# Second copies of rounded theta and phi by VectorE from SBUF, numerator products one block later, three of four late transposed pieces on VectorE

**Profile.** One profiled execution on the slowest core, in us unless ns is written; L12 is line 12 of the kernel. 1 busy time (PEld: TensorE's weight loads), 2 busy tenths in 40 slices (PEclk: granted clock), 3 DMA queues, 4 the chain that ended last, 5 costly groups with the idle time before them and its releaser, 6 DMA issues.

```text
span 659.0 us, 10308 instructions
## 1 busy us (share of the span) xinstructions
PE 591.7 (90%) x3708; PEld 479.5 (73%) x3708; DVE 437.9 (66%) x1077; ACT 287.1 (44%) x526; POOL 109.4 (17%) x108
## 2 busy tenths in 40 slices
PE   4886989988989889897998789999999999999994
PEld 2443773867837678466775679998898988898894
DVE  2775666786657876669514746774758778777846
ACT  4255565356553574623654230002544444545441
POOL 3200500006000041000300000001713413422400
PEclk9588899998999989999999989997999999999998
DMA  6403000030000000000330037860000000000001
GB/s 187 179 2 127 1 1 1 1 128 0 0 0 0 0 1 0 1 1 0 127 133 1 0 117 259 281 237 0 1 1 33 1 32 32 0 32 32 0 33 64
DMA packets 11303, 33.75 MB, mean 51 GB/s; under 512 B 2012, under 2 KB 4735, under 8 KB 10248
## 3 DMA queue, kind: packets, MB, share of 16 engines
q1 hardware_dynamic: 10168, 33.11, 14.1%
q10 hardware_dynamic: 1104, 0.23, 0.2%
HBM read 29.14 MB, written 4.19 MB: 51 GB/s over the span
## 4 chain that ended last, share of the span: by engine, by line
PE 74%; DVE 11%; ACT 9%; issue 4%; DMA 1%; DVEq 0%; ACTq 0%; POOL 0%
PE ps L1169 25%; PE ps L1476 11%; PE ps L1452 9%; PE ps L1411 4%; PE ps L1159 4%; PE ps L1196 3%; PE ps L1275 2%; PE ps L1209 2%; PE ps L1218 2%; ACT phi_stack L448 2%; PE ps L1232 1%; DVE res L1017 1%; PE ps L1266 1%; DVE qk L853 1%; ACT theta_stack L448 1%
## 5 line engine op out<-in xcount | busy, mean ns | idle before, releaser
L582 ACT ACTIVATE h_hi<-ps,b_now 128x512 fp32r<-128x512 f32 x64 | 43.9, 686 | 84.8 <-PE ps L1169 84.6
L1076 DVE TENSOR_TENSOR h_lo<-h_f,h_hi 128x512 fp32r<-128x512 f32 x64 | 46.1, 721 | 51.8 <-ACT h_f L585 51.8
L1476 PE MATMUL ps<-w_hi,h_hi 128*128 128x256 f32 x256 | 72.3, 282 | 0.3 <-issue 0.3
L1476 PE MATMUL ps<-w_lo,h_hi 128*128 128x256 f32 x256 | 72.4, 283 | 0.0
L1476 PE MATMUL ps<-w_hi,h_lo 128*128 128x256 f32 x256 | 72.4, 283 | 0.0
L399 POOL TENSOR_TENSOR xb<-xc,b_now 128x256 f32<-128x256 f32 x32 | 36.1, 1156 | 167.9 <-DVE xc L930 98.7
L1452 PE MATMUL ps<-gate_pick,tv_ring 128*128 128x128 f32 x512 | 59.1, 280 | 0.9 <-DVE idle L917 0.9
L1452 PEld LDWEIGHTS ps<-gate_pick,tv_ring 128*128 128x128 f32 x512 | 58.9, 196 | 0.9 <-DVE idle L917 0.9
L1169 PE MATMUL ps<-xc_hi,w_hi 128*128 128x512 f32 x128 | 53.1, 415 | 2.4 <-DVE xc_lo L980 2.3
L718 DVE TENSOR_REDUCE neg_halves<-ps 128x1 f32<-128x512 f32 x64 | 40.0, 683 | 21.0 <-PE ps L1196 21.0
L1476 PEld LDWEIGHTS ps<-w_hi,h_hi 128*128 128x128 f32 x256 | 48.8, 191 | 3.5 <-issue 0.7
(11 more groups left out here) (217 smaller groups left out, 1284.9 us busy)
## 6 DMA issues: line engine op xcount, KB each, us to landing
tv_ring<-in_L_ffn_tv_W_dram SPq DMA_DIRECT2D x16, 1024.0 KB, 5.0
xin<-in_x_dram SPq DMA_DIRECT2D x4, 1024.0 KB, 5.0
t<-in_x_dram SPq DMA_DIRECT2D x4, 1024.0 KB, 7.0
out_dram<-res SPq DMA_DIRECT2D x7, 512.0 KB, 2.7
w_rows<-in_L_ffn_W_dram SPq DMA_DIRECT2D x2, 1024.0 KB
stage<-in_L_attn_W_qkv_dram SPq DMA_DIRECT2D x1, 768.0 KB
out_dram<-xc SPq DMA_DIRECT2D x2, 256.0 KB, 2.3
stage<-in_L_attn_W_proj_dram SPq DMA_DIRECT2D x1, 256.0 KB
```

The costliest lines, as they stand in the source:

```text
L582: nc.scalar.activation(h_hi[:, j, :], ps[:, j % 2, :], ACT.Relu, bias=b1_now[:, half, j:j + 1])
L1076: nc.vector.tensor_tensor(h_lo[:, j, :], h_f32[:, j % 2, :], h_hi[:, j, :].bitcast(F32), ALU.subtract).then_inc(h_split, 1)
L1476: last = mm(ps[:, 4 + 2 * half + i // 2, (i % 2) * C:(i % 2 + 1) * C], hs[:, j, tok], ws[:, j, :], start=(j == 0 and k == 0 and i % 2 == 0 ...
```

**Old kernel.**

| what | value |
|---|---|
| median of three runs | 659.62 us |
| profiled execution, its own time | 660.71 us |
| profiled execution, span | 659.0 us |
| TensorE matmul busy | 591.7 us (90%) |
| VectorE busy | 437.9 us (66%) |
| ScalarE busy | 287.1 us (44%) |
| GpSimd busy | 109.4 us (17%) |
| mean granted TensorE clock | 0.953 |
| chain that ended last | PE 74%, DVE 11%, ACT 9%, issue 4%, DMA 1% |

**Task.**

```python
# stage 1: non-local block, per batch (n = 1024 tokens, F = 32)
theta = xf @ W_theta + b_theta
phi = xf @ W_phi + b_phi
g = xf @ W_g + b_g
attn = softmax(einsum('bnf,bmf->bnm', theta, phi), axis=-1)
x = x + (einsum('bnm,bmf->bnf', attn, g) @ W_out + b_out)
# stage 2: linear attention with 8 heads on layernorm(t), t the tokens of x
q, k, v = sigmoid(q), sigmoid(k), v / V_DIV
sink_incoming = 1 / (((q + EPS) * (k_sum + EPS)).sum(-1) + EPS)      # and source_outgoing alike, from q_sum
conserved_sink = ((q + EPS) * ((k * source_outgoing).sum(2) + EPS)).sum(-1) + EPS
conserved_source = clip(((k + EPS) * ((q * sink_incoming).sum(2) + EPS)).sum(-1) + EPS, -1, 1)
kv = einsum('bhnd,bhne->bhde', k, v * softmax(conserved_source) * n)
t = t + (q @ kv * sink_incoming * sigmoid(conserved_sink)) @ W_proj.T + b_proj
# stage 3: feed-forward block with merged expert weights and layernorm
```

**Patch.** ScalarE writes each rounded theta and phi once, and VectorE makes the second copy from SBUF, after each residue; the semaphores count accordingly, so a projection half is three pieces on ScalarE instead of five and is no longer cut in two around the rounding of xn2. Of the four late pieces of transposed qk ScalarE takes one and VectorE three, where it was two and two. The numerator products of two tiles come behind tile m = 3, 5, 7 instead of 2, 4, 6, the last ones behind the block as before, and VectorE's sums of numerators are placed later among its small steps of stage 2.

```diff
--- before.py
+++ after.py
@@ -261,7 +261,7 @@
         T_BANKS = (5, 6, 4, 7)
         DOT_BANKS = (4, 6)
         TOK_BANKS = (6, 4)
-        T_ACT = 6
+        T_ACT = 5
         LAG = 2
         SCORE_TILES = TILES - 2
         SMALL_A = 7
@@ -437,15 +437,12 @@
                     nc.scalar.activation(dst[:, c, half * HALF:(half + 1) * HALF], ps[:, first + n, :],
                                          ACT.Copy).then_inc(done, 1)
 
-            def projection(n, i, pieces=range(5)):
+            def projection(n, i):
 
                 half = slice(i * HALF, (i + 1) * HALF)
                 act.wait_ge(proj_ready, n * 2 + i + 1)
-                for k in pieces:
-                    rows, to, dst = ((G_ROWS, G_ROWS, g_t), (THETA_ROWS, THETA_ROWS, theta_stack),
-                                     (THETA_ROWS, PHI_ROWS, theta_stack), (PHI_ROWS, PHI_ROWS, phi_stack),
-                                     (PHI_ROWS, G_ROWS, phi_stack))[k]
-                    ins = nc.scalar.activation(dst[to, half], ps[rows, i, :], ACT.Identity, bias=bias_tpg[rows, 0:1])
+                for rows, dst in ((G_ROWS, g_t), (THETA_ROWS, theta_stack), (PHI_ROWS, phi_stack)):
+                    ins = nc.scalar.activation(dst[rows, half], ps[rows, i, :], ACT.Identity, bias=bias_tpg[rows, 0:1])
                     if dst is not g_t:
                         ins.then_inc(stack_hi, 1)
 
@@ -499,8 +496,7 @@
                         if t >= HT:
                             transposed_qk(b, 0, t - HT)
                 if two:
-                    for g in range(2):
-                        transposed_qk(b, 1, g)
+                    transposed_qk(b, 1, 0)
                 if not two:
                     for i in range(4):
                         round_weights(i)
@@ -546,10 +542,9 @@
                         next_transposed(f, 0, range(4))
                     layer_std(std, mean_var, mv2_ready, std2_ready, b + 1)
                     if ahead:
-                        projection(f, 0, range(3))
+                        projection(f, 0)
                     round_transposed(xn_hi, xn2_t_ready, xn2_hi, 4, b)
                     if ahead:
-                        projection(f, 0, range(3, 5))
                         projection(f, 1)
 
                     for i in range(4):
@@ -660,7 +655,7 @@
             def partner_sums(b):
 
                 dve.wait_ge(qkt_act, b * T_ACT + T_ACT)
-                dve.wait_ge(qkt_dve, b * 2 + 2)
+                dve.wait_ge(qkt_dve, b * 3 + 3)
                 step2(nc.vector.scalar_tensor_tensor(out=sums[:], in0=half_sums[:, :, 0], scalar=EPS_FLOW - N * EPS_FLOW,
                                                      in1=half_sums[:, :, 1], op0=ALU.add, op1=ALU.add))
                 stepped(dve_step2, b)
@@ -704,12 +699,13 @@
 
                 for i in range(4):
                     half = slice(i // 2 * HALF, (i // 2 + 1) * HALF)
-                    stack, rows, residue = ((theta_stack, THETA_ROWS, slice(2 * FB, 3 * FB)),
-                                            (phi_stack, PHI_ROWS, slice(0, FB)))[i % 2]
-                    dve.wait_ge(stack_hi, n * 8 + 2 * i + 2)
+                    stack, rows, residue, copy = ((theta_stack, THETA_ROWS, slice(2 * FB, 3 * FB), slice(FB, 2 * FB)),
+                                                  (phi_stack, PHI_ROWS, slice(0, FB), slice(2 * FB, 3 * FB)))[i % 2]
+                    dve.wait_ge(stack_hi, n * 4 + i + 1)
                     nc.vector.scalar_tensor_tensor(out=stack[residue, half], in0=ps[rows, i // 2, :],
                                                    scalar=bias_tpg[rows, 0:1], in1=stack[rows, half].bitcast(F32),
                                                    op0=ALU.add, op1=ALU.subtract).then_inc(stack_lo, 1)
+                    nc.vector.tensor_copy(stack[copy, half], stack[rows, half]).then_inc(stack_lo, 1)
                 dve.wait_ge(gt_ready, n + 1)
                 nc.vector.tensor_copy(g_tok[:], ps[:, 3, 0:TILES * FB].rearrange("p (t f) -> p t f", f=FB)).then_inc(g_ready, 1)
 
@@ -798,28 +794,26 @@
                     small_weights()
                     sum_numerators(n, [7])
                 if two:
-                    for g in range(2, CHUNKS):
+                    for g in range(1, CHUNKS):
                         transposed_qk(b, g)
                     partner_sums(b)
+                    transposed_dots(b, 0)
                     if one:
                         sum_numerators(n, [1])
-                    transposed_dots(b, 0)
-                    if one:
-                        sum_numerators(n, [2])
                     dve.wait_ge(dots_tok, b * 2 + 1)
                     nc.vector.reciprocal(sink_source[:, :, 0:GROUPS].rearrange("p t (g j) -> p t g j", j=4),
                                          by_tile(ps[:, TOK_BANKS[0]:TOK_BANKS[0] + 2, :])).then_inc(sink_ready, 1)
-
                     if one:
-                        sum_numerators(n, [3])
+                        sum_numerators(n, [2])
+
                     dve.wait_ge(wsum_ready, b + 1)
                     nc.vector.tensor_tensor(weighted[:], ps[:, 4, :], head_pick[:].rearrange("p g d -> p (g d)"),
                                             ALU.mult).then_inc(wsum_masked, 1)
                     if one:
-                        sum_numerators(n, [4])
+                        sum_numerators(n, [3])
                     partner_weighted(b)
                     if one:
-                        sum_numerators(n, [5])
+                        sum_numerators(n, [4, 5])
                     transposed_dots(b, 1)
                     if one:
                         sum_numerators(n, [6, 7])
@@ -1189,7 +1183,7 @@
             def scores(n, u):
 
                 if u == 0:
-                    pe.wait_ge(stack_lo, n * 4 + 4)
+                    pe.wait_ge(stack_lo, n * 8 + 8)
                 if u >= 3:
                     pe.wait_ge(max_done, n * 2 * TILES + u - 2)
                 t, half = u // 2, u % 2
@@ -1220,7 +1214,7 @@
                            stop=True).then_inc(st_ready, 1)
                     if m in between:
                         between[m]()
-                    if m >= 2 and m % 2 == 0:
+                    if m >= 3 and m % 2:
                         weighted_values(m // 2 - 1)
                 weighted_values(TILES // 2 - 1).then_inc(av_ready, 1)
 
@@ -1309,7 +1303,7 @@
                     for i in range(2):
                         projection(0, i)
                 if one:
-                    pe.wait_ge(stack_hi, n * 8 + 8)
+                    pe.wait_ge(stack_hi, n * 4 + 4)
                 if two:
                     transposes(xn1, xn1_ready, TILES, xn1_t_ready, range(4, 8), b, free=gh_done)
                 if one:
```

**After the run.** Run time went up by 1.2%.

The changed kernel takes 666.84 us (median of four runs, 666.31 to 667.3), against 659.0 us of the kernel before (median of four, 656.74 to 662.0): a ratio of 1.0116, 95% interval 1.0073 to 1.0158. It is 1.2% slower; the forecast was 652.2 us. The profiled executions have spans of 665.5 us after and 659.0 us before.

What follows compares the result with a forecast made beforehand. The prediction took a single chain hopping between engines as the bound, not any busy total. Its terms, 6.4 + 1.3 + 1.5 + 2.4 - 3.9 - 0.3 = 7.4 us, took 659.6 us to 652.2 us, range 647.5 to 656.8.

Steps and rivals of the forecast that it cites:

- the price of a copy: VectorE between its last residue and the scores: each 512-element second copy estimated at 0.35 to 0.65 us, taken as 0.5 us.
- strongest case against itself: Copies cost 0.75 us, scores wait 2.3 us in three blocks, numerator products lose 1 us in four: 663 us; slower, chance 0.03.
- 1.3 us in three blocks, 3.9 us: Loss before the scores: four VectorE copies, 2.0 us against 0.7 us free, cost 1.3 us in three blocks, 3.9 us.
- 0.7 us of free time: VectorE between its last residue, started at 160.15, and the scores, started at 161.56: only 0.7 us free for four copies.
- the end of a pass: Batch end: four copies leave ScalarE, 2.8 us, about 2.2 us counting against TensorE's idle time; three ends gain 6.4 us.
- The start of the kernel: At the very start VectorE's share of the copies overlaps ScalarE's, a gain of about 1.3 us.
- the softmax block: Gains from later numerator products, 2.4 us, and one transposed piece fewer on ScalarE, 1.5 us.
- later numerator products: One block later they fill the 1.02 us wait but uncover part of a reciprocal's wait: 0.6 us in four blocks, 2.4 us.
- third transposed piece on VectorE: One piece fewer on ScalarE starts the table load 0.7 us earlier, 0.5 us kept in three blocks: gain 1.5 us.
- one piece, forecast at 0.3 us: In the last batch the extra transposed piece on VectorE costs 0.3 us.

**Why the prediction was wrong.**

The prediction forecast 652.2 us, faster by 7.4 us; the kernel became slower by 7.8 us, 666.84 against 659.0 us.

**The main cause.** VectorE's new copies read SBUF and write SBUF, and such a copy did not run while GpSimd was in one of its two long additions to t (4.6 us each), which start at the same point of the pass, when the normalization is done. Copies of 0.42 us became 1.70 and 3.87 us, in another pass 4.47 us; in three passes VectorE lost about 13.4 us so (what five long copies took above 0.42 us each). With GpSimd's additions put behind the copies by one wait, and nothing else altered, every copy took 0.42 us and the kernel 647.18 us, 19.7 us less. With the copies made from PSUM instead, the additions left in place, every one took 0.74 us and the kernel 650.37 us. The Trainium skill says this in "SBUF — State Buffer", section "Who interferes with whom": VectorE and GpSimd share a pair of SBUF ports, which a copy in a two-port mode or a GpSimd instruction holds for its whole length, and the other "fully blocks"; a VectorE instruction with at most one SBUF input outside those modes does not contend. The traces agree: the copies waited to about 0.3 us past an addition's end, while the residues (theta and phi less their rounded values), with one input from PSUM and one from SBUF, took 0.74 us beside the same additions.

**The step that failed: the price of a copy.** The prediction put each of VectorE's second copies at 0.5 us (0.35 to 0.65 us, from the pace of the normalization, 2.67 us for eight pieces of 256 elements) and held 0.7 us in front of the scores for free, so 1.3 us for the four copies of a pass. Alone a copy of 32x512 does take 0.42 us, inside that range. What it didn't ask is which other engine is at work at that moment: the trace of the kernel before shows GpSimd's additions at 154.58 and 159.11, right over the residues from 157.82 on, behind each of which a copy was to come:

```profile
154.58 4.57 POOL L384 TENSOR_TENSOR t<-t,b_proj_all 128x2048 f32<-128x2048 f32 x1
157.82 0.74 DVE L710 SCALAR_TENSOR_TENSOR theta_stack<-ps,bias_tpg,theta_stack 32x512 fp32r<-32x512 f32 x1
159.11 4.63 POOL L376 TENSOR_TENSOR t<-t,b_out_all 128x2048 f32<-128x2048 f32 x1
```

Its own strongest case against itself put 0.75 us on a copy. The term "1.3 us in three blocks, 3.9 us" measured 15.2 us from the normalization to the first maximum.

The 0.7 us of free time was not there either. With the additions put behind the copies this stretch took 10.8 us in the two full passes, and 9.1 us with the copies left on ScalarE, both at a granted clock of 1.00 up to the scores; the difference of 1.7 us is four copies of 0.42 us, none of them hidden. Against the kernel before, with its 10.3 us, that looks like only 0.5 us, because TensorE ran a part of this stretch at the lower clock there.

**What it had no term for: the clock.** TensorE stood idle 6.17 us in front of the first scores (5.32 and 6.08 us in the two other passes), and then had a granted clock of 0.51 (the level of 1.2 GHz) for 4.8 us, in which a product took 0.63 instead of 0.40 us. In the three passes that is 5.1 us between the first maximum and the mask rows. With the additions behind the copies the wait was 1.44 us, the clock stayed at 1.00, and this stretch took 17.65 us as before the change.

The kernel before has such a time at the lower clock too, at the end of a pass: behind 2.20 us of idle time its sixteen transposes of the normalized tokens took 3.31 us, where the changed kernel, with no such wait, took twice 1.09 us. That gain of about 1.1 us in each of the two full passes lies inside the 15.2 us and hides a part of what the copies cost. A wait does not always bring it: with the copies left on ScalarE TensorE waited 2.19 us at the same place, and its clock stayed at 1.00. Why the two differ is open. The stretch from the normalization to the scores, first in the kernel before and then with the copies left on ScalarE (from:to, length, busy us and count of PE, PEld, DVE, ACT and POOL, granted clock, DMA share, GB/s):

```profile
151.70:161.50 9.80, 8.38 (x48) 7.37 (x49) 8.82 (x17) 6.18 (x12) 7.67 (x5) 0.83 0.00 0
...
147.80:157.00 9.20, 7.50 (x50) 6.45 (x51) 8.67 (x18) 6.40 (x13) 6.99 (x5) 1.00 0.00 0
```

**Right: the end of a pass.** That ScalarE's four fewer copies would shorten the end of three passes by 6.4 us, with TensorE's 2.20 us of idle time as the bound (three times 2.20 would be 6.6), measured 6.0 us (1.4, 2.3 and 2.3). With the copies left on ScalarE the last two of these gains are gone, and with the copies alone they are there. The start of the kernel, where VectorE's copies overlap ScalarE's work, was forecast to gain 1.3 us and gained 1.5 us.

**Right in direction, mis-sized: the softmax block.** The later numerator products (2.4 us) and the third transposed piece on VectorE (1.5 us) were put at 3.9 us together and gained 9.1 us between the mask rows and the reciprocal of the denominators; with the copies back on ScalarE the whole kernel took 649.89 us, 8.2 us less than before. For the products the prediction counted only the wait of 1.02 us in front of the last of them. Its strongest case for the other side, in which these products lose 1 us a block, did not come; by its own terms, the others left as forecast, that case adds up to 665.0 us and not to the 663 us that it gives. Stretches of this block, the kernel before and then the changed one (from:to, length, busy us and count of PE, PEld, DVE, ACT and POOL, granted clock, DMA share, GB/s):

```profile
179.40:207.20 27.80, 24.37 (x176) 12.72 (x175) 17.09 (x23) 14.51 (x30) 0.00 (x0) 1.00 0.00 0
```

```profile
182.70:207.90 25.20, 23.31 (x176) 13.02 (x175) 17.63 (x25) 13.82 (x27) 0.00 (x0) 1.00 0.00 0
```

TensorE's idle time fell from 3.43 to 1.89 us and its busy time for the same 176 instructions by 1.06 us. In the changed kernel the exponentials start 3.2 us behind the mask rows instead of 3.9 us (186.11 after 182.91, against 183.52 after 179.65), which is the piece that left ScalarE. The other 1.9 us of such a pass are put down to the later products and the moved sums, since batch 0, in which no piece moves, gained 1.5 us too; the two parts were not run apart.

**Left open.** The last pass and stage 3 took 2.9 us more in the profile after; nothing there was changed but one piece, forecast at 0.3 us. In the last pass the granted clock was 0.83 in one stretch of 10 us where it had been 1.00 before. With the additions put behind the copies these two parts together took only 0.6 us more than before the change, and with the copies from PSUM 0.4 us less, so it is not taken for a lasting cost.

**What to carry to other kernels.**

Before work is moved to VectorE as an instruction that both reads and writes SBUF, look up in the timeline what GpSimd does in those microseconds: the price of the copy alone (0.42 us) said nothing of the 3.87 us that it took beside an addition of 4.7 us. If both are needed, put GpSimd's work behind the short copies by a wait, where its result is needed late (worth 19.7 us here), or read from PSUM, at 0.74 us a copy. Then ask whether the move pays at all: with the two copies left on ScalarE and the rest of the change kept the kernel took 649.89 us (649.48 to 651.4), so moving them gains 2.7 us with the wait (647.18 us) and nothing from PSUM (650.37 us, 648.33 to 656.44). And a long stall in front of TensorE can cost more than its length: behind 6.17 us the products ran at the lower clock for 4.8 us, behind 1.44 us they did not.

**What was not expected of the hardware.**

- A VectorE copy of 32x512 from SBUF to SBUF, with rounding, takes 0.42 us, against 0.74 us for the same elements from PSUM with the bias added; it is the faster of the two only while GpSimd is quiet. The Trainium skill, "VectorE: DVE Perf Modes", section "Mode 2×_2P — use both read ports for one tensor", has such a copy read one tensor by two ports at once, two results a cycle; the ratio of the two durations fits that, and so does the blocking.
- Where the two GpSimd additions followed one another with no gap, the blocked copy got in between them and went through at 155.44, and the second addition took 4.70 us (4.71 us in the third such pass), where it takes 4.60 to 4.63 us in the kernel before, with no copy waiting. A copy thus waits for the instruction that runs, not for the whole of GpSimd's work.
